# Turning rows on TensorE or by DMA at the start of an eight-core binary-weight feed-forward kernel

**Profiler page.** How to read it: one execution, slowest core, us unless ns; L and a number is a source line. 1 busy time by engine, 2 the same in 40 slices (tenths; PEclk the granted TensorE clock), 3 DMA queues, 4 the chain that set the end, 5 groups by cost and what they waited for, 6 DMA issues and landing times.

```text
span 1896.5 us, 24312 instructions; the slowest of 8 cores (1887.5 to 1896.5 us)
## 1 busy us (share of the span) xinstructions
PE 1835.2 (97%) x8416; PEld 889.7 (47%) x8416; DVE 843.0 (44%) x1179; ACT 683.1 (36%) x850; POOL 208.0 (11%) x355
## 2 busy tenths in 40 slices
PE   3998989999999999999999999999999999999998
PEld 1453434445454444545445454454544445454453
DVE  6766256254545555367323224445344353222232
ACT  5784003224052341514305144352534525143240
POOL 2000134100212212000000000101001010000000
PEclk9999998999999999999999999999999999999999
DMA  9766246567425335177220413615245250402101
GB/s 252 230 210 211 78 147 182 128 181 164 130 99 134 124 100 171 28 201 204 67 89 1 123 67 62 183 35 143 67 104 142 56 145 12 123 33 67 67 1 45
DMA packets 123216, 218.42 MB, mean 115 GB/s; under 512 B 74181, under 2 KB 74278, under 8 KB 123098
## 3 DMA queue, kind: packets, MB, share of 16 engines
q1 hardware_dynamic: 111002, 173.65, 32.6%
q0 software_dynamic: 12096, 43.22, 8.0%
HBM read 158.12 MB, written 41.94 MB: 105 GB/s over the span
## 4 chain that ended last, share of the span: by engine, by line
PE 92%; DMA 3%; DVE 2%; SPq 1%; issue 1%; ACT 0%; DVEq 0%; POOL 0%; ACTq 0%; POOLq 0%
PE K L553 44%; PE K L537 43%; PE K L643 2%; DMA wreg<-w2t 2%; DVE wreg L748 1%; SPq L318 1%; PE K L568 1%; PE K L569 1%; DMA wreg<-w1t 0%; DMA xn_b<-xnb_x 0%; PE K L655 0%; PE K L633 0%; DMA xbr<-x 0%; DMA xn_a<-xnb 0%; SPq L286 0%
## 5 line engine op out<-in xcount | busy, mean ns | idle before, releaser
L537 PE MATMUL K<-xn_a,s1T 128*128 128x512 bf16 x3840 | 849.5, 381 | 40.3 <-DMA xn_a<-xnb_x 28.1
L553 PE MATMUL K<-s2T,g 128*128 128x512 fp8e4 x3904 | 851.2, 380 | 0.0
L537 PEld LDWEIGHTS K<-xn_a,s1T 128*128 128x128 fp8e4 x3840 | 435.3, 113 | 441.3 <-issue 50.3
L1018 ACT ACTIVATE g<-K,b1c_s,alpha 128x512 bf16<-128x512 f32 x512 | 395.6, 774 | 617.8 <-PE K L537 616.5
L553 PEld LDWEIGHTS K<-s2T,g 128*128 128x128 bf16 x3904 | 381.7, 98 | 462.3 <-issue 5.4
L764 DVE SCALAR_TENSOR_TENSOR tmp<-K,alpha 128x512 f32<-128x512 f32 x96 | 66.3, 690 | 318.9 <-PE K L553 318.9
L778 DVE TENSOR_TENSOR preb<-preb,K 128x512 f32<-128x512 f32 x64 | 43.8, 685 | 304.0 <-PE K L569 304.0
L789 DVE SCALAR_TENSOR_TENSOR preb<-preb,rstd,gamma_rep 128x1024 f32<-128x1024 f32 x64 | 82.0, 1281 | 153.3 <-POOL rstd L435 153.3
L1034 ACT ACTIVATE xnb<-xbr,stt 128x1024 bf16<-128x1024 f32 x56 | 67.9, 1235 | 171.3 <-DMA xbr<-x 116.3
L1055 ACT ACTIVATE preb<-zbuf,stt 128x1024 f32<-128x1024 f32 x48 | 59.3, 1235 | 125.0 <-DMA zbuf<-x 124.5
L1065 ACT ACTIVATE junk<-preb 128x1024 bf16<-128x1024 f32 x64 | 67.7, 1058 | 67.0 <-DVE preb L779 62.8
(11 more groups left out here) (143 smaller groups left out, 694.2 us busy)
## 6 DMA issues: line engine op xcount, KB each, us to landing
pring<-x SPq DMA_DIRECT2D x75, 512.0 KB, 4.0
xbr<-x SPq DMA_DIRECT2D x56, 512.0 KB, 5.1
out<-zbuf POOLq DMA_DIRECT2D x55, 512.0 KB, 3.0
wreg<-opwz SPq DMA_DIRECT2D x64, 384.0 KB, 5.4
zbuf<-x SPq DMA_DIRECT2D x48, 512.0 KB, 4.2
wreg<-w1t SPq DMA_DIRECT2D x32, 512.0 KB, 5.4
wreg<-w2t SPq DMA_DIRECT2D x32, 512.0 KB, 4.5
out<-pring POOLq DMA_DIRECT2D x16, 512.0 KB, 6.5
```

Source lines behind the costliest of these rows:

```text
L537: mm = t_.matmul(bank[:, :], s1v[:, m, :, c], src[:, 512 * c: 512 * (c + 1)], start=(c == 0), stop=(c == 7))
L553: mm = t_.matmul(bank[:, :], gsrc[:, 512 * k + 128 * j: 512 * k + 128 * (j + 1)], s2T[:, D * k + 512 * hf: D * k + 512 * (hf + 1)], start= ...
L1018: s.activation(g_of(t)[:, 512 * m: 512 * (m + 1)], KB[q % 3][:, :], AF.Gelu, bias=b1c[:, m: m + 1], scale=alpha1[:, m: m + 1]).then_inc(ac ...
```

**Timings so far.**

| what | value |
|---|---|
| time, median of 3 runs | 1900.67 us (1897.27 to 1904.61) |
| profiled execution, own time | 1898.03 us |
| its span (slowest core, 5) | 1896.5 us; the other cores from 1887.5 |
| PE (TensorE matmul) busy | 1835.2 us, 97% |
| PE's granted clock, mean | 0.992 |
| DVE (VectorE) busy | 843.0 us, 44% |
| ACT (ScalarE) busy | 683.1 us, 36% |
| chain that ended last, share of PE | 92% |

**Reference program.**

```python
def _binarize(w):
    alpha = mean(abs(w), axis=1, keepdims=True)
    return alpha * sign(w)

def ffn(x, w1, b1, w2, b2):            # D = 1024, H = 4096
    h = gelu(x @ _binarize(w1).T + b1)
    return h @ _binarize(w2).T + b2

def attn(x):                           # once per batch: h_mean, a 64 x 64 matrix G, one code of 256
    h_mean = mean(x, axis=1)
    omega = skew(h_mean @ omega_proj_w.T + omega_proj_b)
    G = I + omega + omega @ omega / 2 + omega @ omega @ omega / 6
    lie_out = (x[..., :64] @ G) @ omega_out_w.T + omega_out_b
    vq = codebook[argmax(cosine(h_mean @ vq_proj_in_w.T, codebook))]
    out = x + omega_mix * lie_out + vq_mix * (vq @ vq_proj_out_w.T)
    return rmsnorm(out) * norm_w

xn = layernorm(x)
result = x + attn(xn) + ffn(xn, w1, b1, w2, b2)
```

**Change tried.** Tile 0's rows are turned by TensorE: a matmul of each 128 x 128 block with an identity, four to a PSUM bank, copied out to `xn_a` by VectorE (blocks 0, 1 and 3) and ScalarE (block 2). Tile 1 keeps the DMA, its turns placed behind slabs 7, 8 and 10. alpha1 is made in ten groups, each slab's sums as the weights of a one-column product with ones, so that VectorE only scales a few columns. LAG goes from 6 to 8, the signs between gelus are fewer, the last ones above all, and VectorE's order at the start is rearranged. The turns of tile 2 are issued one a step in steps 0 to 3 of tile 1's output units, where they stood at steps 5, 6 and behind 7.

```diff
@@ -22,7 +22,7 @@
 LN_EPS = 1e-5
 RMS_EPS = 1e-6
 NDEF = 4
-LAG = 6
+LAG = 8
 NOP = 35
 
 
@@ -36,7 +36,8 @@
 TTR_H = {3: (6, 30), 7: (18, 33)}
 CHAIN_AT = {3: 1, 7: 0}
 
-ALPHA_AT = {0: 0, 5: 1, 8: 2, 10: 3, 12: 4, 15: 5, 17: 6, 20: 7}
+ALPHA_G = ((0, 4), (4, 6), (6, 8), (8, 10), (10, 12), (12, 16), (16, 20), (20, 24), (24, 28), (28, 32))
+ALPHA_AT = {1: 0, 5: 1, 7: 2, 8: 3, 9: 4, 11: 5, 14: 6, 17: 7, 19: 8, 22: 9}
 
 XN_AT = {0: 0, 5: 1, 14: 2, 21: 3}
 SQ_AT = {8: 0, 15: 1, 22: 2, 29: 3}
@@ -89,8 +90,14 @@
 def signs_by(i):
 
     if i < LAG:
-        return i + 5
-    return min(64, LAG + 5 + (8 * (i - LAG)) // 5)
+        return i + 4
+    if i < 32:
+        return max(LAG + 3, LAG + 2 + (8 * (i - LAG)) // 5)
+    return signs_by(31) + (3 * (i - 31)) // 5
+
+
+def group_of(i):
+    return [a <= i < b for a, b in ALPHA_G].index(True)
 
 
 def o2_bank(o):
...
@@ -265,6 +274,18 @@
         if 4 <= g < 8:
             return x1buf[:, D * (g - 4): D * (g - 3)]
         return pring[:, D * (g % 3): D * (g % 3 + 1)]
+
+    def trbank(t, j, hf):
+
+        n = 2 * j + hf
+        return KB[(3, 4, 5, 0, 1, 2, 6, 7)[n]] if t == 0 else KB[3 + n % 3]
+
+
+    def tr_by_act(t, j):
+        return j == 2 if t == 0 else j % 2 == 1
+
+    def tr_count(t, j, act):
+        return sum(2 for tt in range(2) for jj in range(4) if (tt, jj) <= (t, j) and tr_by_act(tt, jj) == act)
 
     def rowbuf(t, j):
         if t < 2 and j >= 2:
@@ -349,15 +370,14 @@
             prep_load(g)
         for i in range(4):
             w_load(i)
-        for j in range(4):
-            turn(0, j)
-            prep_load(4 + j)
+        for g in range(4, 8):
+            prep_load(g)
         for i in range(4, 64):
             w_load(i)
-            if i == 7:
-                for j in range(3):
-                    turn(1, j)
-            if i == 9:
+            if i in (7, 8):
+                turn(1, i - 7)
+            if i == 10:
+                turn(1, 2)
                 turn(1, 3)
             if i == 50:
                 prep_upto(10)
@@ -400,12 +420,10 @@
                 if t >= 2 and t < NTILE - 1 and u == 0:
                     turn(t + 1, 2)
                     turn(t + 1, 3)
-                if t == 1 and u == 5:
-                    turn(2, 0)
-                    xb_load(2, 2)
-                if t == 1 and u == 6:
-                    turn(2, 1)
-                    xb_load(2, 3)
+                if t == 1 and u < 4:
+                    turn(2, u)
+                    if u < 2:
+                        xb_load(2, u + 2)
                 if (t, u) in TTR_O:
                     for i in range(*TTR_O[(t, u)]):
                         if i + 4 < NOP:
@@ -414,9 +432,6 @@
                     def_load(t - 9, 3)
                 if NDEF - 1 <= t < NTILE - 1 and u in (4, 6):
                     z_load(t + 1, u // 2 - 2)
-            if t == 1:
-                turn(2, 2)
-                turn(2, 3)
 
 
     def gpsimd_prog(g):
@@ -522,6 +537,24 @@
 
         s1v = s1T[:].rearrange("p (m h c) -> p m h c", h=128, c=8)
 
+        def tr(t, j):
+
+            t_.wait_ge(act_xnb, 4 * t + j + 1)
+            b = rowbuf(t, j)
+            for hf in range(2):
+                n = 2 * j + hf
+                if t == 1 and n >= 3:
+                    jj = (n - 3) // 2
+                    if tr_by_act(1, jj):
+                        t_.wait_ge(act_tr, tr_count(1, jj, True) - 1 + (n - 3) % 2)
+                    else:
+                        t_.wait_ge(dve_tr, tr_count(1, jj, False) - 1 + (n - 3) % 2)
+                bank = trbank(t, j, hf)
+                for c in range(4):
+                    mm = t_.matmul(bank[:, 128 * c: 128 * (c + 1)], b[:, 512 * hf + 128 * c: 512 * hf + 128 * (c + 1)],
+                                   eyeb[:, :], start=True, stop=True)
+                mm.then_inc(pe_tr, 1)
+
         def h1(t, m):
             q = h1_seq(t, m)
             if q >= 3:
...
@@ -622,20 +658,27 @@
 
 
         t_.wait_ge(dve_init, 2)
+        t_.wait_ge(dve_eye, 1)
+        for j in range(4):
+            tr(0, j)
         for i in range(32 + LAG):
             if i < 32:
                 h1(0, i)
             if i in ALPHA_AT:
                 q = ALPHA_AT[i]
-                t_.wait_ge(dve_red, 4 * q + 4)
+                a, b = ALPHA_G[q]
+                t_.wait_ge(dve_red, b)
                 if q >= 2:
                     t_.wait_ge(dve_al, q - 1)
-                t_.matmul(KB[6 + q % 2][:, :], ones128[:, :], wab[:, 512 * (q % 2): 512 * (q % 2 + 1)],
-                          start=True, stop=True).then_inc(pe_al, 1)
+                for w in range(a, b):
+                    e = w % 8
+                    mm = t_.matmul(KB[6 + q % 2][:, w - a: w - a + 1], wab[:, 128 * e: 128 * (e + 1)], ones128[:, 0:1],
+                                   start=True, stop=True)
+                mm.then_inc(pe_al, 1)
             if i >= LAG:
                 h1(1, i - LAG)
 
-        t_.wait_ge(dve_al, 8)
+        t_.wait_ge(dve_al, len(ALPHA_G))
         for k in range(32):
             t_.wait_ge(act_sgn, 33 + k)
             for o in range(5):
@@ -716,24 +759,25 @@
             accum_to(g - 1)
 
         def red(i):
-            q = i // 4
             v.wait_ge(ld_w[i % 4], 16 * (i // 4 + 1))
-            if q >= 2:
-                v.wait_ge(pe_al, q - 1)
+            if i >= 8:
+                v.wait_ge(pe_al, group_of(i - 8) + 1)
             v.tensor_reduce(wab[:, 128 * (i % 8): 128 * (i % 8 + 1)],
                             wslot(i).rearrange("p (h c) -> p h c", c=8),
                             axis=AX.X, op=ALU.add, apply_absolute_value=True).then_inc(dve_red, 1)
 
-        def diag(q):
+        def alpha(q):
+            a, b = ALPHA_G[q]
             v.wait_ge(pe_al, q + 1)
-            if q == 0:
-                v.wait_ge(ld_eye, 16)
-            for r in range(4):
-                i = 4 * q + r
-                dd = v.scalar_tensor_tensor(wab[:, 128 * (i % 8): 128 * (i % 8 + 1)],
-                                            KB[6 + q % 2][:, 128 * r: 128 * (r + 1)], 1.0 / D, eyef[:, :],
-                                            ALU.mult, ALU.mult, accum_out=alpha1[:, i: i + 1])
-            dd.then_inc(dve_al, 1)
+            v.tensor_scalar(alpha1[:, a: b], KB[6 + q % 2][:, 0: b - a], 1.0 / D, None,
+                            ALU.mult).then_inc(dve_al, 1)
+
+        def copy_tr(t, j):
+
+            for hf in range(2):
+                v.wait_ge(pe_tr, 8 * t + 2 * j + hf + 1)
+                v.tensor_copy(xn_of(t)[:].rearrange("p (c q) -> p c q", c=8)[:, 4 * hf: 4 * hf + 4, 128 * j: 128 * (j + 1)],
+                              trbank(t, j, hf)[:, :].rearrange("p (c q) -> p c q", c=4)).then_inc(dve_tr, 1)
 
         def w2abs(kp):
             i = 32 + 2 * kp
...
         stats(0)
         for g in range(1, 4):
             stats(g)
             shift(g - 1)
         shift(3)
+        copy_tr(0, 0)
+        copy_tr(0, 1)
+        copy_tr(0, 3)
         for i in range(4):
             red(i)
         stats(4)
-        for g in range(5, 8):
-            stats(g)
-            shift(g - 1)
-        diag(0)
+        alpha(0)
+        stats(5)
+        shift(4)
+        red(4)
+        stats(6)
+        shift(5)
+        red(5)
+        alpha(1)
+        stats(7)
+        shift(6)
+        red(6)
         shift(7)
-        for q in range(1, 3):
-            for i in range(4 * q, 4 * q + 4):
+        red(7)
+        alpha(2)
+        red(8)
+        red(9)
+        alpha(3)
+        accum(0)
+        red(10)
+        red(11)
+        alpha(4)
+        accum(1)
+        for q in range(5, 10):
+            for i in range(*ALPHA_G[q]):
                 red(i)
-            diag(q)
-            accum(2 * q - 2)
-            accum(2 * q - 1)
-        for q in range(3, 8):
-            for i in range(4 * q, 4 * q + 4):
-                red(i)
-            if q == 3:
-                accum(4)
-                accum(5)
-            else:
-                diag(q - 1)
-                v.drain()
-            if q == 4:
-                accum(6)
-                accum(7)
-                done["acc"] = 8
-        diag(7)
+            if q > 5:
+                alpha(q - 1)
+            if q < 8:
+                accum(2 * q - 8)
+                accum(2 * q - 7)
+        done["acc"] = 8
+        alpha(9)
         v.drain()
         for kp in range(16):
             w2abs(kp)
...
@@ -1027,16 +1083,30 @@
                 src = xbr[:, D * (j % 2): D * (j % 2 + 1)]
                 s.wait_ge(ld_xb[j % 2], 16 * (2 * (t - 2) + j // 2 + 1))
             s.wait_ge(dve_nmr, n + 1)
-            if t == 1 or n in (8, 9):
-                s.wait_ge(ld_tr[j], 16 * t)
+            if t == 1:
+                s.wait_ge(pe_tr, 2 * j + 2)
+            if n in (8, 9):
+                s.wait_ge(ld_tr[j], 16)
             if n >= 10:
-                s.wait_ge(ld_tr[(n - 2) % 4], 16 * ((n - 2) // 4 + 1))
```

(64 more changed lines are left out.)

**Effect.** Faster: a run takes 0.54% less time than it did.

| | time | ratio to the kernel before, 95% interval |
|---|---|---|
| before | 1902.64 us, median beside the runs of the changed kernel | 1 |
| changed | 1890.57 us, median | 0.9946 [0.9932, 0.9961] |

The change saves 0.54%, some 10 us (0.0054 x 1900), where 24 us were forecast. Executions in which one half of the chip ran at a lower clock are left out of the ratios, except one of 1903.83 us, which stands in the ratio of the kernel with the signs of w1 alone earlier, and whose two slow cores are not read.

The account below looks back on a forecast made before the run. Where the change acts, the first 290 us, TensorE was taken as bound by late data. Savings of 5 + 6 + 14 = 25 us, less about 1 for new waits, gave 24 saved: 1876 us, range 1866 to 1890.

Parts of the forecast that it names:

- Tile 2: Before tile 2's first product: the 11.0 us wait for its rows goes, with the slow clock behind it; 13.8 us saved.
- Behind tile 2's start: After the first 290 us of 1896.5: TensorE runs without a gap and nothing changes there.
- The start: TensorE's first work: near 20 us instead of 28.14, 8 us earlier, of which 5 us were kept as saved.
- new waits inside it: In the ramp: new waits take back about 1 us of the summed saving.
- The ramp's end: From 140 to 160 us: fewer signs ahead of gelus recover 38 missing matmuls, 8 us, of which 6 us were kept.
- a risk: At the ramp's end: part of the removed wait may return in the output products, so 6 us kept of 8.
- The rival named in the forecast: At the start: VectorE's six copies and more groups delay first gelus and tile 1's turns; 1895 us; within 0.5%: 0.08.

**Why the forecast was right in its direction and 14 us too far.**

**Main cause of what was measured.** The saving comes from tile 2's turns alone. Issued one a step from step 0 of tile 1's output units in the kernel before, with nothing else changed, they gave a ratio of 0.9928 [0.9904, 0.9953], some 13.7 us; the whole change with those turns put back gave 1.0016 [1.0002, 1.0030], some 3 us more than before. 13.7 less 3.0 is 10.7, and the whole change measured 0.9946, 10.3 us. Each of these carries an interval of 3 to 5 us to either side, so that they meet this closely is partly luck.

**Tile 2, right.** The forecast was that an 11.0 us wait for tile 2's rows goes, with 2.8 us of slow clock behind it, 13.8 us in all. The run with this part alone measured 13.7 (8.9 to 18.2 by its interval, so the agreement to a tenth is luck). The trace shows the wait itself: in the changed kernel tile 2's first product follows the work ahead of it without a wait, at 279.16 us instead of 288.67, and from the end of the five output units to that product it is 77.5 us where it was 88.7. Behind a wait TensorE's rows can be slow: in the changed kernel eight matmuls that began at 66.50 us took 3.37 us until the next eight, 421 ns each, and those at 72.60 took 1.72 us, 215 ns each, which are the levels of 1.2 and 2.4 GHz. The Trainium skill, TensorE: Matmul & The Clock Gate, Part 1, gives 426.7 and 215.7 ns from start to start for 512 columns at those clocks; these rows agree.

**Behind tile 2's start, not nothing.** The forecast was that nothing changes there. In the changed kernel TensorE waits 2.0 to 4.0 us on every core for VectorE to take an output unit out of PSUM (`tmp`, L808), on core 5 most of it between 1100 and 1500 us; the kernel before waits 0 to 1.4 us for this, and with tile 2's turns alone it is 0 to 2.5. That takes back about the 2.8 us of slow clock. Why VectorE comes later there was not looked for.

**The start, right in size, worth nothing.** The forecast put the first product near 20 us; it came at 20.86, 7.3 us earlier. Of this 5 us were counted as saved. The step that failed is the one from an earlier start to an earlier end: it took the ramp for TensorE's own work with waits at its two ends, and put new waits inside it at about 1 us. The ramp is also a stream of 64 weight slabs through four slots, and a slot is loaded again only when VectorE has summed it and ScalarE has taken its sign. In the changed kernel the signs of w1 stand later in ScalarE's order (11 through steps 7 to 9, where the kernel before had 12 to 15). The DMA queue waited 63.6 us for signs of w1 instead of 37.9 (57.8 to 63.6 over the eight cores, against 31.7 to 37.9), the slabs of w1 came late to TensorE, and the first absolute sum of w2 came at 119.5 us instead of 106.3. The forecast had the ramp end 10 us earlier (5 for the start, 6 for its end, less 1); on the mean of the cores it ended at 164.1 us instead of 160.0, 4 us later. Those 14 us are the size of the miss. The last sign of w2 also came later, at 200.3 us instead of 182.8, but TensorE waited for it on one core of eight, for 1.23 us.

**The ramp's end, right in place, given back elsewhere.** The forecast was that fewer signs ahead of gelus take away the waits from 140 to 160 us, worth 6 us. They did: 94 matmuls stand there instead of 56. It named as a risk that part of the wait comes back in the output products. It came back earlier instead, from 60 to 100 us (117 products with w1's signs instead of 163), since the sign that delays a gelu is the same one that frees the slot for the next slab. The forecast counted only the first of these two effects of a sign.

**What shows that it is the signs of w1.** With only those put back to their old pace, and the signs of w2 left late, the ramp ended at 155.0 us instead of 165.6, the five output units at 192.9 instead of 201.6, and the ratio was 0.9907 [0.9879, 0.9935]: 7 us below the changed kernel, and some 9 us when its one execution of 1903.83 us is left out. It is also 4 us (0.9928 - 0.9907) below the kernel with tile 2's turns alone, but these two intervals overlap, so that the earlier start is worth something once the signs are right is likely and not shown. With the signs of w2 early as well, the waits from 60 to 100 us went too, but TensorE's waits for gelus summed to 20.8 us instead of 10.9, 11.8 of them from 115 us on behind signs of w2, the ramp ended as late as in the changed kernel (164.2 us on the mean of the cores, against 164.1), and nothing was saved beside it. Both halves are needed: early signs of w1 for the stream, late signs of w2 for the gelus.

**The rival named in the forecast, VectorE's work at the start.** It named six copies and the alphas on VectorE as what might delay the ramp. One wait of that kind is there: a block's statistics stand behind an alpha that waits for TensorE, and the product at 43.42 us came 4.64 us late. With the statistics ahead of that alpha the wait was 3.00 us, the waits behind it grew from 2.56 to 3.18 and from 3.66 to 4.62 us, and the ramp ended at 162.0 us on the mean of the cores instead of 164.1. So it is some 2 us of the loss, and not the main part. With all signs early the same edit brought the ramp's end from 164.2 to 160.7 us; with the signs of w1 alone early it was not tried.

**What stays open.** The stream over w2 takes 75 to 83 us from its first absolute sum to its last sign in these kernels (119.5 to 200.3 changed, 109.0 to 191.5 with the signs of w1 early, 106.3 to 182.8 before). The absolute sums, 3.7 us for two slabs, are 57.6 us of that; how the rest divides between the loads and the order of the four slots was not measured. LAG and the groups of alpha1 were not changed by themselves.

**What to carry to other kernels.**

An operation that frees a buffer has two prices: what it delays in its own engine's order, and what it delays by holding the buffer; moving it later lowers the first and raises the second, and both have to be counted. A start that comes earlier is worth only what the slowest stream up to the next common point gives back: find that stream's first and last item in the trace before counting the microseconds. Where a change has several parts, look first for a wait that nothing else runs beside, as tile 2's was; it is the part that can be added up.

**What the hardware showed beside this.**

Four one-column products in f32 cost TensorE nearly as much as one of 512 columns. The four, eight instructions, in the changed kernel, and the one product with 512 columns, two instructions, in the kernel before:

```profile
25.69 1.08 PEld L675 LDWEIGHTS K<-ones,wab 128*128 128x128 f32 x8
25.90 0.95 PE L675 MATMUL K<-ones,wab 128*128 128x1 f32 x8
...
26.71 3.61 PE L573 MATMUL K<-xn_a,s1T 128*128 128x512 bf16 x16
```

```profile
42.37 0.41 PEld L633 LDWEIGHTS K<-wab,ones 128*128 128x128 f32 x2
42.58 1.02 PE L633 MATMUL K<-wab,ones 128*128 128x512 f32 x2
...
43.44 1.89 PE L537 MATMUL K<-xn_a,s1T 128*128 128x512 bf16 x8
```

From the start of the alpha products to that of the next product is 0.81 us (25.90 to 26.71) against 0.86 us (42.58 to 43.44); the weight loads of the one-column products alone are busy 1.08 us for eight. The new alphas save VectorE its diagonal, and TensorE almost nothing.

The length of a wait alone does not tell whether the clock falls. In the changed kernel TensorE idled 2.56 us, did eight one-column products in 1.6 us, and then took 3.57 us for the eight matmuls at 66.50; with all signs earlier, these eight, behind 3.53 us of idling, ran at full speed:

```profile
118.82 1.89 PE L573 MATMUL K<-xn_b,s1T 128*128 128x512 bf16 x8 [3.53 <-ACT g L1074]
```
